# Keys and values of all contexts at the front, written tables for the order of steps, and idle products at the end

### What does this kernel compute?

```python
def layer(x, ctx, mask, xattn, ffn, g_xattn, g_ffn):      # x [64,64,128], ctx [64,64,96]
    x = x + tanh(g_xattn) * xattn(layernorm(x), ctx, mask)
    return x + tanh(g_ffn) * ffn(layernorm(x))
# xattn: layer 0: 16 heads of 8, context normed;  layer 1: 16 heads of 8;  layer 2: 8 heads of 64
#        layer 3: 2 heads of 64, context normed, keys = cat(ctx, x), queries and keys RMS-normed, mask
q, k, v = x @ Wq, ctx @ Wk, ctx @ Wv
o = softmax(q @ k.T * scale) @ v @ Wo
# ffn:   layer 0: 32 experts, top 6; layer 1: 8, top 2; layer 2: 8, top 2; each with shared ones
#        layer 3: 4 experts of width 256 with a layernorm inside, top 2, and a layernorm of the mix
y = sum_e weight_e(x) * ((silu(x @ w1[e]) * (x @ w3[e])) @ w2[e])
```

### What was edited?

1. The generators yield no times. `in_turn` follows one written table per engine, which lists generator names in the order of their steps.
2. The context keys and values of A2 and A3 (`l2_context_*`, `l3_context_*`) run at the front, in banks 0 to 3, which the experts need only later. The intermediates of A3's keys lie in `raw1`, the buffer of F1's weights, whose load now waits for them. The wait of A1 on `k3_ready` is gone; the expert loop of F0 waits for the keys' and values' evacuations.
3. In F3 of the second group, TensorE does 10 products of the identity with itself before the group's first wait, and 20 after its up products; nothing reads their result.
4. Some waits are written out that the planned order implied.

```diff
-def in_turn(*programs):
-    at = [[next(program), i] for i, program in enumerate(programs)]
-    while at:
-        soonest = min(at)
-        try:
-            soonest[0] = next(programs[soonest[1]])
-        except StopIteration:
-            at.remove(soonest)
+def in_turn(order, programs):
+    for program in programs.values():
+        next(program)
+    for word in order.split():
+        name, _, times = word.partition("*")
+        for _ in range(int(times or 1)):
+            next(programs[name], None)
+TENSOR_ORDER = """
+keysA0 A0.0 keysA0*2 A0.0 keysA1 keysA2*3 A0.0 keysA1 A0.0 keysA2 A0.0 keysA2 A0.0*2 keysA2 A0.0 keysA2*2 keysA3
+frontF0.0 keysA3 A0.1 frontF0.0 upF0.0 keysA3 upF0.0 A0.1 upF0.0*2 A0.1*2 upF0.0*2 frontF0.0 A0.1 upF0.0 downF0.0
...
+F3.0 downF2.1*5 F3.0 downF2.1 F3.0 A3.1 F3.0 A3.1*2 F3.0*2 A3.1 F3.0*6 A3.1 F3.0 A3.1 F3.0*2 A3.1 F3.0 A3.1*7 F3.1*15
+SCALAR_ORDER = """
+gates*2 keysA0*2 A0.0 keysA0 A0.0 keysA1 keysA2*2 keysA0 keysA1 A0.0*3 keysA2*2 A0.0 keysA2*4 keysA3 frontF0.0 keysA3
+frontF0.0 gateF0.0 A0.1 gateF0.0 A0.1 keysA3 gateF0.0*2 A0.1 gateF0.0*2 A0.1 gateF0.0*2 A0.1 gateF0.0*2 A0.1
...
+    K.keys3 = Views()
+    K.keys3.kraw, K.keys3.ksq, K.keys3.knormed = (K.keys3.take(raw1, TILES, D) for _ in range(3))
...
@@ def sync_program
     spread_weights(nc, sp, K, F0, 0)
+    sp.wait_ge(K.k3T_psum, 1)
     load_experts(F1)
@@ def small_tensor
-    if (p, g) == (A1, 0):
-        pe.wait_ge(K.k3_ready, 1)
@@ def l2_context_tensor
-CONTEXT_BANKS = (CA, CB, CC, CA, CB, CC, CA, CB)
+K2_BANKS, V2_BANKS = (1, 2, 3, 1), (2, 0, 3, 1)
+K3_BANK, V3_BANKS = 2, (0, 1)
     for j in range(PAIRS2):
-        yield CONTEXT + j
+        yield
         if j == 0:
-            attention_banks_free(pe, K, A1, 0)
-        if j >= 3:
-            pe.wait_ge(K.k2_ready, j - 2)
+            pe.wait_ge(K.padded, 5)
+            pe.wait_ge(K.ctxT_loaded, 16)
+            pe.wait_ge(K.w_c_loaded, 16)
+            pe.wait_ge(K.k_ready, 1)
+        elif j == 1:
+            pe.wait_ge(K.v_ready, 1)
+        elif j == 2:
+            pe.wait_ge(K.k_ready, 2)
+        else:
+            pe.wait_ge(K.k2_ready, 1)
...
@@ def experts_front_tensor
+    elif (p, g) == (F0, 0):
+        pe.wait_ge(K.k3_ready, 1)
@@ def experts_up_tensor
         if p == F0 and g == 0 and j == 0:
-            pe.wait_ge(K.k_ready, 2)
-            pe.wait_ge(K.v_ready, 2)
-            pe.wait_ge(K.cT_ready, 2)
+            pe.wait_ge(K.v2_ready, TILES)
+            pe.wait_ge(K.v3_ready, 1)
@@ def l3_experts_tensor
+    def idle_matmuls(n):
+        for _ in range(n):
+            mm(bank[CB][:, 0:P], K.ident[:, :], K.ident[:, :], start=True, stop=True)
...
     if g:
+        idle_matmuls(10)
         pe.wait_ge(L.x_done.sem, L.x_done.ended(F3, 0))
...
     up(1)
+    if g:
+        idle_matmuls(20)
```

More of the change, by code:

```diff
@@ new lines @@
+"""
+VECTOR_ORDER = """
+padded*2 context normA0.0*3 context normA0.1 normA0.0 padded normA0.1*2 A0.0*3 rows A0.0*3 selectors A0.0 normA0.1
+A0.0 normF0.0*4 keysA3*2 frontF0.0*2 gateF0.0 frontF0.0 gateF0.0 frontF0.0 gateF0.0 frontF0.0 gateF0.0*2 frontF0.0*2
+A0.1 gateF0.0 A0.1 frontF0.0 gateF0.0 frontF0.0 gateF0.0*4 A0.1 gateF0.0 A0.1 gateF0.0*5 A0.1 gateF0.0*6 A0.1*2
+gateF0.0 A0.1 normF0.1 gateF0.0 normF0.1 gateF0.0 normF0.1 gateF0.0 keysA3 normF0.1 gateF0.0*6 frontF0.1*2 gateF0.0
+frontF0.1 gateF0.1 frontF0.1*5 gateF0.1*3 gateF0.0 normA1.0 gateF0.1 normA1.0*2 gateF0.1 frontF0.1 normA1.0 gateF0.1*8
@@ L68 @@
+scaleF1.0*7 normF1.1 scaleF1.0*4 normA2.0 scaleF1.1*5 normA2.0 scaleF1.1*5 normF2.0 scaleF1.1*6 scaleF2.0*2 normA2.1
+scaleF2.0*2 normA2.1 scaleF2.0*4 normF2.1 normA3.0*2 A3.0*2 scaleF2.1*8 normF3.0*3 normA3.1 F3.0 normA3.1 F3.0 A3.1*2
+F3.0 normF3.1*3 F3.1*3
+"""
 class Signal:
@@ L367, in allocate @@
     K.v = {p: carve(K, p) for p in PHASES}
+    K.keys3 = Views()
+    K.keys3.kraw, K.keys3.ksq, K.keys3.knormed = (K.keys3.take(raw1, TILES, D) for _ in range(3))
+    K.keys3.kss, K.keys3.krms = K.keys3.take(raw1, TILES * 2), K.keys3.take(raw1, TILES * 2)
     return K
@@ L559, in normed_vector @@
         dve.bn_stats(L.stats[:, i, :], K.X[:, t, :]).then_inc(steps.sem, steps.one())
-    yield at + 0.2
+    yield
+    before = previous(p, g, ATTENTION if p in ATTENTION else EXPERT)
+    if before:
+        dve.wait_ge(L.y_ready.sem, L.y_ready.value(*before, 1))
+        dve.wait_ge(L.steps.sem, L.steps.ended(*before))
     dve.wait_ge(steps.sem, steps.value())
@@ L563, in normed_vector @@
         dve.bn_aggr(L.mv[:, i, :], L.stats[:, i, :]).then_inc(steps.sem, steps.one())
-    yield at + 0.4
+    yield
     dve.wait_ge(steps.sem, steps.value())
     dve.tensor_scalar(L.rstd[:, 0, :], L.mv[:, :, 1], a, b, ALU.mult, ALU.add).then_inc(steps.sem, steps.one())
-    yield scaled
+    yield
+    if before:
+        dve.wait_ge(L.yT_psum.sem, L.yT_psum.value(*before, 1))
     dve.wait_ge(L.factors.sem, L.factors.value(p, g, 1))
@@ L942, in l2_context_tensor @@
     for t in range(TILES):
[L943 to L949, removed]
+        yield
+        if t == 1:
+            pe.wait_ge(K.v_ready, 2)
+        else:
+            pe.wait_ge(K.k2_ready, {0: 2, 2: 3, 3: 4}[t])
         for y in range(2):
             for h in range(2):
-                last = mm(K.bank[banks[PAIRS2 + t]][half(h), y * n:(y + 1) * n], c[:, t * P + y * SEQ:t * P + (y + 1) * SEQ],
+                last = mm(K.bank[V2_BANKS[t]][half(h), y * n:(y + 1) * n], c[:, t * P + y * SEQ:t * P + (y + 1) * SEQ],
                           w[:, :, h, :], start=True, stop=True)
@@ L1038, in l2_tensor @@
     scores(0)
-    yield at + 4.4
+    yield
     scores(1)
-    yield at + 5.9
+    yield
     turned(0)
-    yield at + 6.8
+    yield
     if g == 0:
@@ L1047, in l2_tensor @@
     weighted(0)
-    yield at + 7.0
+    yield
     turned(1)
-    yield at + 8.0
+    yield
     weighted(1)
-    yield at + 8.3
+    yield
     output_turned(0)
-    yield at + 9.1
+    yield
     project(0)
-    yield at + 9.3
+    yield
     output_turned(1)
-    yield at + 10.0
+    yield
     project(1)
@@ L1085, in l2_scalar @@
             .then_inc(K.q_ready.sem, 1)
-    yield at + 5.2
+    yield
     probs(0)
-    yield at + 6.1
+    yield
     probs(1)
-    yield at + 6.4
+    yield
     turned(0)
-    yield at + 7.4
+    yield
     turned(1)
-    yield at + 8.7
+    yield
     output_turned(0)
-    yield at + 9.6
+    yield
     output_turned(1)
@@ L1129, in added @@
         residual(nc, dve, K, p, g, i, TG * g + i, K.bank[PROJ_L2[i]][:, 0:P])
-    yield at + 4.2
+    yield
     highest(0)
-    yield at + 4.6
+    yield
     shift(0)
-    yield at + 5.1
+    yield
     highest(1)
-    yield at + 5.5
+    yield
     shift(1)
-    yield at + 7.7
+    yield
     outputs(0)
-    yield at + 8.6
+    yield
     outputs(1)
-    yield at + 9.5
+    yield
     added(0)
-    yield at + 10.4
+    yield
     added(1)
 def l3_context_tensor(nc, pe, K):
-    W, mm, c, at = K.w[A3], nc.tensor.matmul, K.cT[A3], CONTEXT + 8
-    yield at
+    W, mm, c = K.w[A3], nc.tensor.matmul, K.cT[A3]
+    yield
+    pe.wait_ge(K.padded, 5)
+    pe.wait_ge(K.w_c_loaded, 16)
+    pe.wait_ge(K.cT_ready, 2)
+    pe.wait_ge(K.v2_ready, 1)
+    for t in range(TILES):
+        last = mm(K.bank[K3_BANK][:, t * D:(t + 1) * D], c[:, t * P:(t + 1) * P], W["kc"], start=True, stop=True)
+    last.then_inc(K.k3_psum, 1)
+    yield
     pe.wait_ge(K.v2_ready, TILES)
[L1154 to L1157, removed]
     for t in range(TILES):
@@ L1179, in l3_context_scalar @@
+    act.activation(V.kraw.rearrange("p t d -> p (t d)"), bank, ACT.Copy).then_inc(K.k3_raw, 1)
+    yield
     act.wait_ge(K.v3_psum, 1)
     act.activation(K.vd[A3][half(0), :, :, :, 0:DH2].rearrange("p t y h d -> p (t y) h d"),
-                   K.ps[half(0), CA:CB + 1, :].rearrange("p b (n h d) -> p (b n) h d", n=4, h=2), ACT.Copy)\
+                   K.ps[half(0), lo:hi + 1, :].rearrange("p b (n h d) -> p (b n) h d", n=4, h=2), ACT.Copy)\
         .then_inc(K.v3_ready, 1)
-    yield at + 3.5
+    yield
@@ L1192, in l3_context_vector @@
+    dve.wait_ge(K.k3_steps, 1)
+    dve.tensor_scalar(V.kss, V.kss, 1.0 / DH2, 1e-16, ALU.mult, ALU.max).then_inc(K.k3_steps, 1)
+    yield
+    dve.wait_ge(K.k3_factors, 1)
+    dve.wait_ge(K.k3_raw, 2)
+    dve.tensor_tensor(V.knormed.rearrange("p t (h d) -> p (t h) d", h=2), V.kraw.rearrange("p t (h d) -> p (t h) d", h=2),
+                      V.krms.unsqueeze(2).to_broadcast([P, 2 * TILES, DH2]), ALU.mult).then_inc(K.k3_normed, 1)
+    yield
     dve.wait_ge(K.mask_loaded, 32)
@@ L1286, in l3_tensor @@
     scores(0)
-    yield at + 7.3
+    yield
     scores(1)
-    yield at + 9.2
+    yield
     turned(0)
-    yield at + 9.8
+    yield
     if g == 0:
@@ L1295, in l3_tensor @@
     weighted(0)
-    yield at + 9.9
+    yield
     turned(1)
-    yield at + 10.6
+    yield
     weighted(1)
-    yield at + 10.8
+    yield
     output_turned(0)
-    yield at + 11.3
+    yield
     project(0)
-    yield at + 11.4
+    yield
```

(106 more changed lines are left out.)

433 lines of the change are left out of this document (207 added, 226 removed).

### What does the profiler show before the change?

The page is one execution under the profiler, slowest core; times in us unless marked ns, Lnnn a source line. Parts: engine busy times, 40 slices in busy tenths (PEclk is TensorE's granted clock), DMA queues, the critical chain, the costliest instruction groups (busy, mean ns, idle before and its releaser), DMA issues.

```text
span 317.9 us, 4890 instructions; the slowest of 8 cores (309.9 to 317.9 us)
## 1 busy us (share of the span) xinstructions
PE 254.8 (80%) x1742; PEld 186.3 (59%) x1742; DVE 205.7 (65%) x654; ACT 113.9 (36%) x265; POOL 110.4 (35%) x163
## 2 busy tenths in 40 slices
PE   1774879999798997999988998898589977775473
PEld 1343548767566875578766876776357743553172
DVE  5693697445959479776878767583637572784254
ACT  1534225333435322452234322543135214640431
POOL 3662102646327255260615253620244142202200
PEclk9978599999979999999999999999858977895858
DMA  7980005980055000770021000000000000000000
GB/s 180 324 272 3 0 4 135 281 299 0 3 123 145 2 0 1 203 287 2 0 78 57 2 1 0 2 2 0 0 1 3 0 1 2 0 0 18 0 2 17
DMA packets 6088, 19.47 MB, mean 61 GB/s; under 512 B 1600, under 2 KB 2544, under 8 KB 5680
## 3 DMA queue, kind: packets, MB, share of 16 engines
q1 hardware_dynamic: 6064, 19.16, 20.5%
HBM read 18.81 MB, written 0.34 MB: 60 GB/s over the span
## 4 chain that ended last, share of the span: by engine, by line
PE 41%; DVE 25%; issue 19%; ACT 8%; POOL 6%; DMA 1%; POOLq 0%; DVEq 0%; ACTq 0%
PE ps L1560 6%; PE ps L1561 5%; PE ps L1575 5%; PE ps L1883 3%; DVE work L1663 3%; DVE work L1656 3%; PE ps L759 2%; PE ps L768 2%; PE ps L612 2%; DVE attn L878 2%; ACT attn L829 2%; POOL work L1646 1%; POOL expert_rstd L587 1%; DVE expert_yt L570 1%; ACT attn L834 1%
## 5 line engine op out<-in xcount | busy, mean ns | idle before, releaser
L1646 POOL TENSOR_TENSOR work<-work 128x256 f32<-128x256 f32 x64 | 46.0, 743 | 54.2 <-DMA work<-c_scratch 34.1
L1656 DVE SCALAR_TENSOR_TENSOR work<-work,ps 128x256 f32<-128x256 f32 x88 | 36.6, 415 | 38.9 <-ACT work L1617 38.5
L1617 ACT ACTIVATE work<-ps 128x256 f32<-128x256 f32 x88 | 33.5, 381 | 61.0 <-PE ps L1561 60.7
L1575 PE MATMUL ps<-work,raw 128*128 128x256 f32 x176 | 51.8, 389 | 2.8 <-POOL work L1646 2.4
L1560 PE MATMUL ps<-yT_expert,raw 128*128 128x256 f32 x144 | 46.7, 407 | 0.0
L1561 PE MATMUL ps<-yT_expert,raw 128*128 128x256 f32 x144 | 44.7, 393 | 0.0
L1663 DVE SCALAR_TENSOR_TENSOR work<-work,ps 128x256 f32<-128x256 f32 x88 | 36.8, 418 | 2.4
L1575 PEld LDWEIGHTS ps<-work,raw 128*128 128x128 f32 x176 | 30.8, 190 | 9.3 <-POOL work L1646 4.5
L1561 PEld LDWEIGHTS ps<-yT_expert,raw 128*128 128x128 f32 x144 | 28.7, 199 | 4.4
L1560 PEld LDWEIGHTS ps<-yT_expert,raw 128*128 128x128 f32 x144 | 25.6, 200 | 8.6 <-issue 5.8
L587 POOL TENSOR_TENSOR expert_rstd<-expert_rstd,minus_half 128x2 f32<-128x2 f32 x10 | 7.0, 705 | 60.6 <-DVE expert_rstd L566 60.0
(11 more groups left out here) (237 smaller groups left out, 464.5 us busy)
## 6 DMA issues: line engine op xcount, KB each, us to landing
work<-c_scratch SPq DMA_DIRECT2D x16, 256.0 KB, 7.1
raw<-in_experts SPq DMA_DIRECT2D x3, 1152.0 KB, 14.9
raw<-in_experts SPq DMA_DIRECT2D x4, 768.0 KB, 9.8
work<-c_scratch SPq DMA_DIRECT2D x4, 512.0 KB, 5.7
raw<-in_experts SPq DMA_DIRECT2D x2, 960.0 KB, 12.8
w_x<-in_w_x SPq DMA_DIRECT2D x1, 896.0 KB, 16.0
w_c<-in_w_c SPq DMA_DIRECT2D x1, 576.0 KB, 8.6
raw<-in_experts_up SPq DMA_DIRECT2D x1, 512.0 KB, 11.5
```

The lines of the kernel that those rows point to most:

```text
L1575: nc.tensor.matmul(d_bank[:, 0:GC], weight(K, p, j, 2), V.prod[chunk_number(p, g, j) % PRODS], start=j == 0, stop=j == J - 1).then_inc(K.d ...
L1617: act.activation(V.th[n % 3], K.bank[up_bank(p, g, j)][:, 0:GC], ACT.Tanh, scale=0.5).then_inc(K.th_ready.sem, 1)
L1646: pool.tensor_tensor(prod, prod, V.c[:, r, :], ALU.mult).then_inc(K.hid_made.sem, 1)
L1656: dve.scalar_tensor_tensor(out=V.gate[n % 2], in0=V.th[n % 3], scalar=1.0, in1=bank[:, 0:GC], op0=ALU.add, op1=ALU.mult).then_inc(K.gate_m ...
```

### What were the times without the change?

| | before |
|---|---|
| median of 3 runs, us | 319.04 (315.63 to 319.71) |
| profiled execution, its own time, us | 319.66 |
| span of its slowest core, us | 317.9 |
| spans of all cores, us | 309.9 to 317.9 |
| TensorE (PE) busy | 254.8 us, 80% |
| VectorE (DVE) busy | 205.7 us, 65% |
| ScalarE (ACT) busy | 113.9 us, 36% |
| GpSimd (POOL) busy | 110.4 us, 35% |
| granted clock, slowest core / median of the dies | 0.906 / 0.931 and 0.924 |

### What was predicted before the run?

Where the change acts, TensorE was taken to bound the kernel, busy all 8.00 us from 64 to 72 us. The sum was 319.0 - 10.5 + 4.5 + 1.8 - 3.3 - 1.0 = 310.5 us, between 303 and 317 us.

### What happened to the run time?

The kernel now needs 10.5% less time.

The kernel after takes 284.76 us (median of 4 runs, 284.04 to 285.49), against 318.83 us for the kernel before, measured beside it: 34.1 us less. The ratio is 0.8948, with a 95% interval from 0.8881 to 0.9015. It is faster, and by four times what was forecast.

A forecast was written before the change was run, and what follows sets the result against it.

The forecast's parts named there:

- the written tables keep nearly the old order elsewhere: zero: Outside the moved products and idle products, the written tables were taken to keep nearly the old order, worth zero.
- 10.5 us leave a full TensorE, 4.5 us come back, 1.8 us of evacuations are added, 3.3 us are won by the clock: Context products leave 64 to 72 us (-10.5); at the front 4.5 don't fit idle time, evacuations add 1.8, clock saves 3.3.
- A front kept busier may hold its clock: At the front, 6.78 us of TensorE work at clock 0.51 would take 3.5 us at full clock, 3.3 us less.
- The idle products give 1.0 us: At the end, idle products cover waits; 6.81 us at clock 0.71 would take 4.8 us, half of 2.0 us counted.
- The way to a slower kernel: Moved steps, 10.5 us, and eight evacuations, 4.8 us, delay the first expert loop, clock low: 323.8 us; over 2% slower 0.05.

### Why was the prediction wrong?

The forecast was 310.5 us, faster, within 303 to 317 us; measured are 284.8 us. The direction was right, the size missed by 26 us. The step that failed is the term that was put at nothing, "the written tables keep nearly the old order elsewhere: zero".

**The main cause is the written order of the steps.** With the contexts' products left in their old place and only the order from there on changed, the kernel took 299.43 us, 19.5 us less than the 318.9 us before. With the contexts at the front it made 26.2 us, 314.67 to 288.48 us. Taken one after the other, the 34.1 us are made up so:

| step, one after the other | us |
|---|---|
| contexts' keys and values to the front, planned order | -4.2 |
| written order up to the end of F0 (first layer's experts) | -8.7 |
| written order in F1 (second layer's experts) | -8.4 |
| written order from F2 on | -9.1 |
| idle products in the last stage | -3.7 |

These are differences of medians. By the ratios to the kernel before the same steps are 3.5, 7.8, 8.9, 8.7 and 4.6 us, so each size is good to about 1 us. The size of a step depends on what came before it: the contexts' move is worth 11.0 us once the order is the written one.

**How the order works** is shown at three places. First, with the contexts moved and the old order kept, VectorE's addition to x, which ends the first expert stage, stood behind the next group's routing: its operand was ready at 76.3 us, it started at 80.19 us, and TensorE waited 4.4 us; in the written order it starts 0.04 us behind the product. The stage behind it took 38.6 us at a clock of 0.93 in the old order, and 33.1 us at 1.00 in the new one. Second, in the second layer's experts of group 1 the same products took 38.6 us in the old and 32.8 us in the new order, at clocks of 0.98 and 1.00, with TensorE idle for 4.9 and 0.8 us. Third, in F2 of group 1 and F3 of group 0 the old order ran at clocks of 0.79 and 0.82. Idle products in TensorE's waits, in the old order, brought these stages from 34.8 and 26.9 us to 30.3 and 23.3 us, which is what the new order has without them (30.4 and 23.2 us). Higher clocks, 1.00 and 0.93, are thus worth as much there as the new order is. But the new order ran F2 of group 1 at 0.89, and at that clock the old order took 32.6 us on another core; F3 of group 0 took 24.6 us in the old order at 0.93, the clock that it had in the new one. So 2.2 of the order's 4.4 us and 2.3 of its 3.7 us go with the clock; 2.2 and 1.4 us remain at the same clock. The idle products in these waits and in the last stage together took the kernel from 305.98 to 294.55 us with no step moved.

**The terms of the sum, one by one.**
- "10.5 us leave a full TensorE, 4.5 us come back, 1.8 us of evacuations are added, 3.3 us are won by the clock": a net gain of 7.5 us was forecast. The move alone brought 4.2 us, in the written order 11.0 us. The front was forecast to end 3.0 us later (4.5 + 1.8 - 3.3), and with the move alone it did so by 2.8 us (first attention of group 1 at 59.0 against 56.2 us), in the kernel after by 6.1 us. What fell short with the move alone is the stage behind it, from which the products had left: it became 7.2 us shorter (28.8 to 21.6 us). The 10.5 us were themselves too few, as the fourth attention's key products and their transposes, 1.1 and 0.9 us, were not counted; the fourth attention's products stood behind the stretch from 64 to 72 us, at 78.7 to 88.2 us. The new wait on VectorE, whose addition stood 3.9 us behind its operand, is the most likely reason for the shortfall; no run took that wait away alone.
- "A front kept busier may hold its clock": right, 1.00 in the kernel after where it had been 0.85 and 0.51.
- "The idle products give 1.0 us": the mechanism was right, the size too small. They gave 3.7 us; the last stage's clock rose from 0.76 to 0.93. I had halved the bound of one window of 10 us, but the whole stage of about 29 us ran at a low clock.
- "Elsewhere zero": wrong by 26.2 us. I had read the first lines of the tables and taken the rest for the old order written out. The page before had the room for it in plain sight: TensorE idle for 63.1 of 317.9 us, and a clock digit of 9 in only two of the last ten of its 40 slices.
- The way to a slower kernel, all moved steps delaying the first expert loop with a low clock, did not come: the clock was full and the delay 6 us.

**What stays open.** Which moves within F1 bring the 8.4 us is not settled. The tables of the four engines depend on each other, and one engine's new table beside the others' old ones was not tried. Nor were idle products tried in the written order before the last stage, so what a full clock would still add to it is unknown. That GpSimd's scaled products and the norms are waited for less is read from the waits; that this is due to single steps is only argued.

### What carries over to other kernels?

Where each engine has one queue, the order of its program is a resource like a bank or a buffer. When work is taken out of a stage, order the queues anew: here moving 12.5 us of products to the front brought 4.2 us in the old order and 11.0 us in the new. A diff that rewrites an order has to be compared to its end, engine by engine, before its effect is called nil. And before a schedule is changed for a stage with a low clock, fill its waits with products that nothing reads: it is a change of a few lines, and here, with those of the last stage, it brought 11.4 us. To tell what part of a gain is clock and what part is waiting, compare cores that had the same clock: here about half of the order's gain in two stages was clock.

### What did the runs show that was not expected?

- With TensorE busy for 2.03 us and then for 1.94 us of 4 us, its clock went to 0.50 within the second stretch and stayed there for 12 us more, although it was busy 10.5 us of them. No wait in those two stretches was over 1.9 us; with the waits filled the stage was 4.5 us shorter.
- 31 calls for idle products in the waits of F2, A3 and F3, beside the 30 of the last stage, shortened the kernel by 11.4 us, of which 4.5 and 3.6 us came in F2 of group 1 and F3 of group 0, and raised the cores' mean clocks from a range of 0.918 to 0.946 to one of 0.978 to 0.992.
- The clock was not needed for a good part of the order's gain: F2 of group 0 ran at 1.00 in both orders, with the contexts at the front, and took 25.9 us in the planned and 23.4 us in the written one.
